# Two splits moved earlier in the opening stretch of a cross-attention kernel

## What was changed

On ScalarE and on VectorE the split of block 9 moves ahead of the first query chunk (`query_hi(0, 0)` and `query_lo(0, 0)`), where it used to stand behind it together with that of block 10. On VectorE the remainder of block 15 moves ahead of `normalize(1)`, which it used to follow. No instruction is added, removed or resized.

```diff
@@ ScalarE's list
-            split_hi(0, 1, 2, 3, 4, 5, 6, 7, 8)
+            split_hi(0, 1, 2, 3, 4, 5, 6, 7, 8, 9)
             query_hi(0, 0)
-            split_hi(9, 10)
+            split_hi(10)
             query_hi(0, 1)
             split_hi(11, 12, 13)
             exponentials(0)
@@ VectorE's list
-            split_lo(0, 1, 2, 3, 4, 5, 6, 7, 8)
+            split_lo(0, 1, 2, 3, 4, 5, 6, 7, 8, 9)
             query_lo(0, 0)
-            split_lo(9, 10)
+            split_lo(10)
             query_lo(0, 1)
             split_lo(11, 12)
             row_max(0)
...
             split_lo(14)
             row_max(2)
+            split_lo(15)
             normalize(1)
-            split_lo(15)
             normalize(2)
             split_lo(16)
             turned_lo(0)
```

## What the kernel has to compute

```python
memory_proj = einsum('bme,de->bmd', memory, W_mem)
scores = einsum('bnd,bmd->bnm', x, memory_proj) / sqrt(512)
attn = softmax(scores)
memory_context = einsum('bnm,bmd->bnd', attn, memory_proj)
gate = sigmoid(einsum('bnf,df->bnd', concat([x, memory_context]), W_gate) + b_gate)
out = rmsnorm(x + gate * memory_context, norm_w)
```

## Baseline

| | |
|---|---|
| median of 3 runs | 125.65 us (125.37 to 125.92) |
| the profiled execution | 125.98 us, of which the span is 124.3 us |
| TensorE matmuls | 116.0 us busy (93%), 561 instructions |
| VectorE | 72.4 us (58%), 111 instructions |
| ScalarE | 55.0 us (44%), 99 instructions |
| GpSimd | 18.2 us (15%), 25 instructions |
| mean granted TensorE clock | 0.987 |

### Profiler output for the unedited kernel

How to read it: one execution, slowest core, us unless ns; L and a number is a source line. 1 busy time by engine, 2 the same in 40 slices (tenths; PEclk the granted TensorE clock), 3 DMA queues, 4 the chain that set the end, 5 groups by cost and what they waited for, 6 DMA issues and landing times.

```text
span 124.3 us, 1567 instructions
## 1 busy us (share of the span) xinstructions
PE 116.0 (93%) x561; PEld 96.3 (77%) x561; DVE 72.4 (58%) x111; ACT 55.0 (44%) x99; POOL 18.2 (15%) x25
## 2 busy tenths in 40 slices
PE   6799999999999999999999999999999999999900
PEld 6678788688888888888888888888888888888900
DVE  0397979887999401656856856856400012774791
ACT  4597576459887913735236226226000030233241
POOL 2000000000000698780100100100100000011030
PEclk9999999999999999999999999999999999999995
DMA  3999992237956750000220220320400000034204
GB/s 61 340 378 242 392 392 83 106 121 191 294 175 191 221 205 0 0 0 0 84 84 5 84 84 0 84 84 11 158 5 0 0 0 0 0 124 132 84 4 165
DMA packets 8215, 14.25 MB, mean 115 GB/s; under 512 B 912, under 2 KB 1680, under 8 KB 8208
## 3 DMA queue, kind: packets, MB, share of 16 engines
q1 hardware_dynamic: 7776, 13.50, 32.9%
q10 hardware_dynamic: 432, 0.66, 1.8%
HBM read 12.06 MB, written 2.10 MB: 114 GB/s over the span
## 4 chain that ended last, share of the span: by engine, by line
PE 87%; DMA 3%; DVE 3%; ACT 2%; issue 1%; POOLq 1%; POOL 1%; DVEq 0%; ACTq 0%
PE wide L605 18%; PE wide L671 18%; PE acc L655 18%; PE wide L683 9%; PE wide L698 8%; PE acc L580 7%; PE wide L619 6%; PE wide L633 4%; DMA ring<-xT 3%; DVE neg_max L413 1%; DVE probs L420 1%; ACT squares L335 1%; POOLq L29 1%; DVE gate L460 1%; DVE gate L453 1%
## 5 line engine op out<-in xcount | busy, mean ns | idle before, releaser
L437 DVE TENSOR_TENSOR wgT_lo<-acc,wgT_hi 128x512 fp32r<-128x512 f32 x4 | 2.6, 685 | 21.2 <-ACT wgT_hi L324 21.2
L303 ACT ACTIVATE probs<-wide,neg_max 128x1024 f32<-128x1024 f32 x8 | 8.9, 1116 | 11.6 <-DVE neg_max L413 11.6
L270 POOL TENSOR_TENSOR rstd<-mean_sq,neg_half 128x1 f32<-128x1 f32 x8 | 4.6, 574 | 61.2 <-ACT squares L335 60.1
L605 PE MATMUL wide<-ctxT_hi,qT_hi 128*128 128x512 f32 x32 | 12.9, 402 | 0.0
L605 PE MATMUL wide<-ctxT_hi,qT_lo 128*128 128x512 f32 x32 | 12.6, 394 | 0.0
L605 PE MATMUL wide<-ctxT_lo,qT_hi 128*128 128x512 f32 x32 | 12.5, 391 | 0.0
L328 ACT ACTIVATE gate<-gate 128x512 f32<-128x512 f32 x8 | 5.1, 632 | 16.1 <-DVE gate L447 16.1
L413 DVE TENSOR_REDUCE neg_max<-wide 128x1 f32<-128x1024 f32 x8 | 9.8, 1224 | 3.5 <-PE wide L605 3.3
L426 DVE TENSOR_TENSOR pT_lo<-wide,pT_hi 128x1024 fp32r<-128x1024 f32 x8 | 9.8, 1223 | 3.4 <-ACT pT_hi L312 3.4
L312 ACT ACTIVATE pT_hi<-wide 128x1024 fp32r<-128x1024 f32 x8 | 8.2, 1028 | 6.9 <-PE wide L619 6.9
L265 POOL TENSOR_TENSOR wgT_lo<-ring,wgT_hi 128x512 fp32r<-128x512 f32 x4 | 5.4, 1379 | 40.0 <-ACT wgT_hi L291 40.0
(11 more groups left out here) (86 smaller groups left out, 237.1 us busy)
## 6 DMA issues: line engine op xcount, KB each, us to landing
ring<-ctxT SPq DMA_DIRECT2D x8, 256.0 KB, 4.2
ring<-w_gateT SPq DMA_DIRECT2D x8, 256.0 KB, 4.6
ring<-ctxN SPq DMA_DIRECT2D x8, 256.0 KB, 4.5
xr<-x_rows SPq DMA_DIRECT2D x8, 256.0 KB, 2.7
out<-res SPq DMA_DIRECT2D x7, 256.0 KB, 2.0
ring<-xT SPq DMA_DIRECT2D x6, 256.0 KB, 5.8
ring<-w_mem SPq DMA_DIRECT2D x4, 128.0 KB, 4.6
ring<-xT ACTq DMA_DIRECT2D x2, 256.0 KB, 4.5
```

Source lines behind the costliest of these rows:

```text
L303: nc.scalar.activation(probs[:, j % PROBS].rearrange("p (h m) -> p h m", h=2), wide[:, banks("scores", j)], ACT.Exp, bias=neg_max[:, j:j + 1],
L605: last = nc.tensor.matmul(wide[:, banks("scores", j), h], qT_s[left][:, c, rows], ctxT_s[right][:, c, cols], start=(c == 0 and (left, righ ...
```

## Timing with the edit

Faster: a run takes 0.57% less time than it did.

Over 19 runs each, the changed kernel takes 125.01 us as a median and the kernel before 125.82 us. The ratio is **0.9943, 95% interval 0.9921 to 0.9964**: 0.57% faster, which is 0.72 us of 125.82 (0.45 to 0.99). Every ratio here is of fast runs alone, which leaves out the slow ones (among them one of 241.08 us in the first version with GpSimd), while the medians are of all runs. The forecast was 0.86 us, 0.68%, and 124.79 us. Of the 0.22 us between 124.79 and 125.01, 0.17 is the starting point: the three runs that the forecast started from had a median of 125.65, the 19 have 125.82.

The account below looks back on a forecast made before the run. TensorE was taken to bound the kernel, its steps plus holes setting the end. Closing two holes, 0.305 + 0.555 = 0.86 us, took the median from 125.65 to 124.79 us, range 124.4 to 125.4.

Parts of the forecast that it names:

- TensorE's holes set the time: TensorE, busy throughout from 24.00 to 116.50 us: a hole closed early comes back in full at the end, 0.86 us together.
- A: Missed matmul beat on TensorE, 13.14 to 13.90 us, waiting for the second query chunk's `qT_lo`: 0.305 us, all recovered.
- B: Missed matmul beat on TensorE, 22.30 to 23.31 us, before tile 0's turn, waiting for `xT_lo`: 0.555 us, all recovered.
- What a hole costs is read from the beat of the matmuls, not from the wait of the weight load: On TensorE the missed beats give 0.86 us; the rival that whole waits return, 1.1 us, had chance 0.03.
- C: New hole in the profile after, at TensorE's first use of the first chunk's `qT_lo`: 0.185 us, not in the forecast sum.
- `normalize(1)` later costs nothing: On VectorE `normalize(1)` starts 0.60 us later relative to `row_max(2)`, yet ends about 22.7, before its probabilities are read behind 25 us.
- The next wait on VectorE swallows the gain: Rival: the 0.86 us is spent at the `wgT_lo` wait between 30 and 38 us, leaving 125.65 us; chance 0.08.
- Block 9 ahead of the first chunk costs nothing, with 0.25 us to spare: Block 9's split fits ScalarE's idle time before `query_hi(0, 0)` at 10.39, its result there at about 10.2.
- the rival that ends on the slower side: Block 9 lands late and holds up `query_hi(0, 0)` on ScalarE; at a landing of 10.7 all gain is lost; chance 0.04.
- its free margin and its slope: Block 9's split may start up to 0.3 us late, at about 9.9, for nothing; each tenth beyond costs a tenth.
- the steps: The prediction's count for block 9's split on ScalarE and VectorE: free until about 9.9 us, then each tenth later costs a tenth.

Follow-up runs that it names:

- the first version with GpSimd: Changed kernel with the remainder of block 9 formed on GpSimd instead of VectorE; ratio to the kernel before 0.9933.
- block 9 alone: Kernel before with only the move of block 9, on both ScalarE and VectorE; ratio to the kernel before 0.9974.
- the changed kernel's second: The changed kernel measured once more, with nothing altered; median 124.90 us against 126.06 us for the kernel before beside it.

## Review

### Why the prediction was right, and where not

*TensorE's holes set the time.* Right. Closed early, they came back at the end: from the turn of tile 0 to TensorE's end nothing moved (93.18 and 93.21 us).

*A, 0.305, by VectorE's chain.* Right: 0.32 by itself in the profile, and nothing when only ScalarE's half was done.

*B, 0.555, independent of A.* Right: 0.52 by itself with A still open; alone the other part left B at 0.565.

*What a hole costs is read from the beat of the matmuls, not from the wait of the weight load.* Right. The two parts alone gave 0.84 us in the profiles, where the waits had 1.1; and C cost 0.185 where its load waited 0.34 (the load of 11.73, behind the matmul that started at 11.43). So the rule of the Trainium skill that weight loads overlap a running matmul only in other row groups (TensorE: Matmul & The Clock Gate, "Part 3: Packing small matmuls — row/col tiling") doesn't hold for these loads: by it the two waits of 0.4 and 0.7 would have come back whole, 1.1 us, where the two parts gave 0.84. The measured time alone couldn't tell: its interval ends at 0.99, but 1.1 less what C takes would lie within it.

*`normalize(1)` later costs nothing.* Right: from the turn of tile 0 to that of tile 1 it is 3.65 us after (22.30 to 25.95) and 3.63 before.

*The next wait on VectorE swallows the gain.* It didn't; the wait of 0.2 us moved along unchanged in size.

*Block 9 ahead of the first chunk costs nothing, with 0.25 us to spare.* This is the step that failed, in part. I took both ends of the spare time from one execution, as if the first sum and block 9's landing kept their distance. They don't: the split began 0.91, 0.57 and 0.27 us before the sum ended in three profiles with this order (block 9 alone, and the changed kernel's second and first). In the last one C took 0.185 us back, so 0.66 us of the 0.86 came in that execution and 0.84 (11.76 to 10.92) in that of the second run of the same kernel. The measured 0.72 us lies between the two, but its interval, 0.45 to 0.99, takes in 0.86 as well: that the gain is less than forecast is shown by the profile of one execution, and how often C opens in the others isn't known. The mechanism is the one I had named as the rival that ends on the slower side, with its free margin and its slope right; what I had wrong was to treat it as all or nothing instead of taking a tenth or two of it off the sum.

*The profile's own times.* The span fell by 1.0 instead of 0.9, and the turn of tile 0 came at 22.30 instead of 22.45, since the first score came 0.35 us earlier (11.20 against 11.55), which the forecast didn't have. Ahead of the first score the change adds only block 9's split, which can delay it and not bring it forward, and 0.35 besides the 0.66 in every execution would be 1.01 us, just outside the measured interval.

### What to carry to other kernels

On an engine that sets the time, find the holes as missed beats between the starts of its instructions, then ask which queue the late operand's producer stood in and what was ahead of it; a reorder that fills a producer's idle time is free as long as its input is there in that time, and worth the hole. But an instruction that waits for a load, put ahead of one that the critical engine needs, makes that engine depend on the load: work out how long before the need it must land, and compare that with how the landing varies between executions, not with one of them. A spare engine that does the work, instead of the one whose list stands before the load, can take away its share of that dependence (here 0.06 us lost where the steps gave 0.19, in one profile).

### What the runs showed of the hardware that was not expected

The start of a kernel is less fixed than the rest. In the ten profiles here of this kernel and its variants the first query matmul starts anywhere from 5.18 to 5.81 us. The four earliest (5.18 to 5.33) are all of kernels with both moves, but the fifth of these starts at 5.63, and the five without both start at 5.54 to 5.81; whether that is chance isn't shown. Also the distance of block 9's split to the end of the first sum varies by over 0.6 us among three with the same order, while the stretch of some 93 us from the turn of tile 0 to TensorE's end repeats to 0.03 us between the profiles before and after.
